# Moving the key and value tables of the second attention into the first attention

## The diff under test

Only ORDER changes. L.0 goes from behind G0a.0 to behind Sl.2, ahead of the transpose of the attention output of block 0 (A5a.0). T.0 and T.1, which stood between the up and down projections of block 1, go directly behind the output projection of block 0 (A5b.0), ahead of A2.1. Every other piece keeps its place in the list; no instruction is added or dropped.

```diff
-    ... A1.1.4 Sl.8 A1.1.5 Sl.2
-    Sl.5 A5a.0 A5b.0 A2.1 A3.1.4 F0s.0 F0a.0 A3.1.0 F0b.0 ...
+    ... A1.1.4 Sl.8 A1.1.5 Sl.2 L.0
+    Sl.5 A5a.0 A5b.0 T.0-1 A2.1 A3.1.4 F0s.0 F0a.0 A3.1.0 F0b.0 ...
...
-    F0d.1 D.1.0 U.1.3 G0a.0 L.0 D.1.1 G0c.0 U.1.4 D.1.2 T.0 U.1.5 G0d.0 R.1.0 U.1.6 R.1.1 D.1.3 T.1 U.1.7 R.1.2
+    F0d.1 D.1.0 U.1.3 G0a.0 D.1.1 G0c.0 U.1.4 D.1.2 U.1.5 G0d.0 R.1.0 U.1.6 R.1.1 D.1.3 U.1.7 R.1.2
```

More of the change, by code:

```diff
@@ L51 @@
     A0s.0 P.0 A0a.0 K.0 A0b.0 Sh.0 W0.0 A1.0.0-1 Sh.1 A1.0.2-3 Sh.2 A1.0.4-5 A2.0 A0s.1 A3.0.4 Sl.3 A0a.1 Sl.7
-    Sl.0-1 Sl.6 Sl.4 A3.0.0 A0b.1 A3.0.1-2 V.0 Y.0 A3.0.3 A1.1.0-1 A4.0 A1.1.2-3 A4t.0 A1.1.4 Sl.8 A1.1.5 Sl.2
-    Sl.5 A5a.0 A5b.0 A2.1 A3.1.4 F0s.0 F0a.0 A3.1.0 F0b.0 A3.1.1 F0c.0 A3.1.2-3 F0g.0 A4.1 U.0.0 A4t.1 A5a.1
+    Sl.0-1 Sl.6 Sl.4 A3.0.0 A0b.1 A3.0.1-2 V.0 Y.0 A3.0.3 A1.1.0-1 A4.0 A1.1.2-3 A4t.0 A1.1.4 Sl.8 A1.1.5 Sl.2 L.0
+    Sl.5 A5a.0 A5b.0 T.0-1 A2.1 A3.1.4 F0s.0 F0a.0 A3.1.0 F0b.0 A3.1.1 F0c.0 A3.1.2-3 F0g.0 A4.1 U.0.0 A4t.1 A5a.1
     F0h.0 U.0.1 D.0.0 A5b.1 U.0.2 F0s.1 F0d.0 U.0.3 D.0.1-2 F0a.1 U.0.4 F0b.1 D.0.3 F0c.1 U.0.5-6 R.0.0-2 F0e.0
-    F0g.1 R.0.3 D.0.4-5 U.0.7 F0h.1 Rb.0 U.0.8 D.0.6 R.0.4-5 U.1.0 R.0.6 D.0.7-8 R.0.7-8 F2.0 G0s.0 U.1.1-2
-    F0d.1 D.1.0 U.1.3 G0a.0 L.0 D.1.1 G0c.0 U.1.4 D.1.2 T.0 U.1.5 G0d.0 R.1.0 U.1.6 R.1.1 D.1.3 T.1 U.1.7 R.1.2
[L57 to L60, removed]
+    F0g.1 R.0.3 D.0.4-5 U.0.7 F0h.1 Rb.0 U.0.8 D.0.6 R.0.4-5 U.1.0 R.0.6 D.0.7-8 R.0.7-8 F2.0 G0s.0 U.1.1-2 F0d.1
+    D.1.0 U.1.3 G0a.0 D.1.1 G0c.0 U.1.4 D.1.2 U.1.5 G0d.0 R.1.0 U.1.6 R.1.1 D.1.3 U.1.7 R.1.2 F0e.1 D.1.4 U.1.8
+    D.1.5 R.1.3 O.0.0 D.1.6 Rb.1 R.1.4 G0b.0 Ot.0 R.1.5-6 D.1.7-8 R.1.7-8 F2.1 G0s.1 O.0.1 G1.0.0 G0a.1 G1.0.1
+    Pk.0.0 O.0.2 O.0.4 G0c.1 G1.0.2 O.0.3 G0d.1 G1.0.3 Pk.0.1 G1.0.4 Pk.0.2 N.0 Pk.0.3-4 G2a.0 O.1.0 G0b.1 Ot.1
+    G2b.0 G1.1.0 O.1.1 G2c.0 O.1.2 Pk.1.0 O.1.3 G1.1.1 G3a.0 Pk.1.1 G1.1.2 O.1.4 Pk.1.2 G3b.0 G1.1.3 G3s.0 G1.1.4
+    Pk.1.3 G3c.0 Pk.1.4 G2a.1 G3d.0 G2b.1 G2c.1 G3a.1 G3b.1 G3s.1 G3c.1 G3d.1
 """
```

## What the kernel has to compute

```python
x = x + tanh(g_xattn[0]) * xattn0(layernorm(x), ctx)       # softmax attention, 16 heads of 8, 154 keys
x = x + tanh(g_ffn[0])   * moe(layernorm(x))               # router, 8 experts and a shared one, 128 -> 512 -> 128
x = x + tanh(g_xattn[1]) * xattn1(ctx, ctx, layernorm(x))  # deformable: each query and head reads 5 places
x = x + tanh(g_ffn[1])   * (layernorm(x) @ W[idx] + b[idx])

def xattn1(k, v, q, mask, ...):
    K, V = k @ Wk.T + bk, v @ Wv.T + bv                    # depend on ctx alone: the tables of the change
    off = (q @ Wq.T + bq) @ Woff.T + boff
    sign_lens = (1 - mask).sum(-1) - 1.0                   # depends on the mask alone: the lengths
    loc_x = mod(ref + off + loc, sign_lens)
    ix = ((loc_x / (key_len - 1) * 2 - 1 + 1) * key_len - 1) / 2
    i0 = floor(ix); i1 = i0 + 1; dx = ix - i0
    sk = 0.5 * ((1 - dx) * K[i0] + dx * K[i1])             # 0 where the index is outside
    sv = 0.5 * ((1 - dx) * V[i0] + dx * V[i1])
    attn = softmax(q_heads / sqrt(8) . sk)
    return (attn . sv) @ Wo.T + bo
```

## Where the time went without the edit

| what | value |
|---|---|
| time, median of 3 runs | 152.27 us (151.50 to 153.19) |
| the profiled execution: its time, its span | 151.15 us, 149.4 us |
| busy share: TensorE, VectorE, ScalarE, GpSimd | 71%, 62%, 37%, 18% |
| TensorE busy, 30 to 40, 40 to 50, 50 to 60, 60 to 70, 70 to 80, 80 to 90 us | 7.33, 9.74, 9.18, 10.00, 8.89, 9.97 of 10 us |
| granted TensorE clock, 38 to 39, 40 to 43, 44 to 50 us | 1.00, 0.50, 1.00 |
| granted TensorE clock, 88 to 92, 96 to 100 us | 1.00, 0.50 |
| lengths (L903 ends them), VectorE | 72.00 to 73.85 us |
| VectorE idle behind them, ended by TensorE's L555 | 0.58 us |
| TensorE, four matmul pairs of one table | 2.5 us |
| output projection of block 0 added to X (L794, VectorE) | 38.22 us |

### One profiled run, no edit

How to read it: one execution, slowest core, us unless ns; L and a number is a source line. 1 busy time by engine, 2 the same in 40 slices (tenths; PEclk the granted TensorE clock), 3 DMA queues, 4 the chain that set the end, 5 groups by cost and what they waited for, 6 DMA issues and landing times.

```text
span 149.4 us, 3034 instructions; the slowest of 8 cores (147.1 to 149.4 us)
## 1 busy us (share of the span) xinstructions
PE 105.7 (71%) x1137; PEld 81.1 (54%) x1137; DVE 92.1 (62%) x285; ACT 54.7 (37%) x150; POOL 27.4 (18%) x44
## 2 busy tenths in 40 slices
PE   6742929988599799999997995476581265960423
PEld 2241408855266689999866695465471264940212
DVE  3437879676624632577582262866978499789430
ACT  3070895612054758656638351111125020210000
POOL 7580039500104100410100000110056000100010
PEclk9996555999879999999999999655555567586555
DMA  5769999920000000000000599900029950000000
GB/s 133 131 132 342 302 238 279 230 64 0 0 4 0 2 4 0 0 4 0 7 0 11 111 202 241 309 19 4 11 92 236 355 201 0 7 0 18 0 0 18
DMA packets 11815, 13.84 MB, mean 93 GB/s; under 512 B 1927, under 2 KB 8728, under 8 KB 11801
## 3 DMA queue, kind: packets, MB, share of 16 engines
q1 hardware_dynamic: 11385, 13.26, 32.2%
q10 hardware_dynamic: 416, 0.39, 0.9%
HBM read 13.44 MB, written 0.21 MB: 91 GB/s over the span
## 4 chain that ended last, share of the span: by engine, by line
PE 29%; issue 28%; DVE 16%; DMA 12%; ACT 6%; SPq 5%; POOL 1%; POOLq 0%; DVEq 0%; ACTq 0%
PE DOWN L716 6%; DMA w1f<-in_w 6%; DMA OHR<-scratch_positions 5%; PE UP L706 5%; ACT W L439 3%; PE SUM L666 2%; PE SUM L664 2%; DVE OHM L1037 2%; PE MISC L549 2%; DVE cx L1073 2%; POOL rstd L340 1%; PE RING L639 1%; PE SUM L610 1%; PE RING L642 1%; SPq L283 1%
## 5 line engine op out<-in xcount | busy, mean ns | idle before, releaser
L485 ACT ACTIVATE hT<-UP,b1c 128x128 f32<-128x128 f32 x72 | 20.1, 372 | 8.7 <-PE UP L706 8.4
L340 POOL TENSOR_TENSOR rstd<-ve,mhalf 128x1 f32<-128x1 f32 x8 | 5.2, 655 | 86.8 <-DVE ve L778 86.8
L716 PE MATMUL DOWN<-W,hT 128*128 128x128 f32 x144 | 19.0, 280 | 0.0
L716 PEld LDWEIGHTS DOWN<-W,hT 128*128 128x128 f32 x144 | 17.1, 192 | 0.7 <-ACT hT L485 0.2
L743 PE MATMUL RING<-TAB,OHM 128*128 128x32 f16 x320 | 10.4, 188 | 9.6 <-issue 7.8
L743 PEld LDWEIGHTS RING<-TAB,OHM 128*128 128x128 f16 x320 | 10.2, 105 | 10.7 <-issue 8.3
L706 PE MATMUL UP<-xnTf,W 128*128 128x128 f16 x216 | 14.5, 219 | 0.0
L503 ACT ACTIVATE GV<-RING 128x256 f32<-128x256 f32 x10 | 3.8, 383 | 26.3 <-PE RING L746 26.3
L706 PEld LDWEIGHTS UP<-xnTf,W 128*128 128x128 f16 x216 | 13.1, 98 | 0.5
L746 PE MATMUL RING<-TAB,OHR 128*128 128x128 f16 x80 | 10.0, 306 | 0.0
L936 DVE TENSOR_REDUCE nmax<-RING 128x3 f32<-128x462 f32 (+1 forms) x12 | 6.8, 584 | 3.6 <-PE RING L624 2.9
(11 more groups left out here) (227 smaller groups left out, 219.3 us busy)
## 6 DMA issues: line engine op xcount, KB each, us to landing
OHM<-scratch_positions SPq DMA_DIRECT2D x10, 512.0 KB, 9.6
w1f<-in_w SPq DMA_DIRECT2D x3, 768.0 KB, 10.2
W<-in_w SPq DMA_DIRECT2D x3, 768.0 KB, 12.3
OHR<-scratch_positions SPq DMA_DIRECT2D x8, 160.0 KB, 6.8
W<-in_w SPq DMA_DIRECT2D x1, 512.0 KB
M<-in_mats SPq DMA_DIRECT2D x1, 440.5 KB
Wq<-in_wq ACTq DMA_DIRECT2D x1, 256.0 KB, 4.1
Wk<-in_wk SPq DMA_DIRECT2D x1, 256.0 KB, 4.8
```

Of the source, the lines that this page charges most:

```text
L340: pool.tensor_tensor(rstd[:, b], ve[:, b], mhalf[:], ALU.pow).then_inc(rstd_ready, 1)
L485: last = act.activation(hT[:, i % HSLOTS, chunk], UP[:, i % 2, chunk], ACT.Silu, scale=1.0 / W1SCALE, bias=b1c[:, piece[2] * NC + c:piece[ ...
L716: last = pe.matmul(o, hT[:, i % HSLOTS, c * T:(c + 1) * T], W2[:, e, c, :], start=(c == 0), stop=(c == NC - 1))
```

## Timing with the edit

Slower: a run takes 9.5% more time than it did.

The changed kernel took 166.69 us (median of 4 runs, 166.37 to 167.15) against 152.73 us (median of 4, 151.50 to 154.12) for the kernel before on the same chip: 1.0946 times as long, interval 1.0864 to 1.1027. Set beside the kernel before on another chip it took 166.45 us against 152.79 us, 1.0821 times (1.0746 to 1.0897). Some runs of any kernel fall into a slower state, and here, as in all that follows, a ratio compares fast runs alone while a median is of all runs. By the medians the change costs 14.0 and 13.7 us on the two chips, by the ratios 14.4 and 12.5 us; the prediction was 163.0 us, at most 166.0.

The account below looks back on a forecast made before the run. At the new place it took a chain of single steps through VectorE, TensorE and the exponentials as the bound; 10.7 + 2 - 1.8 = 10.9 us slower, 163.1 us; predicted 163.0 us, between 160.0 and 166.0 us.

Parts of the forecast that it names:

- Bound and place: Block 1 maxima transpose at 39.66 us waits for both tables' round trips, 10.7 us later; the dense stretch behind absorbs nothing.
- The round trips: Each table's whole trip through the PSUM bank shared with the maxima transpose delays that transpose: 4.0 and 4.9 us.
- The lengths: 1.85 us of small VectorE instructions ahead of the addition to X at 38.22 us, delaying it about 1.7 us.
- The clock: TensorE, idle half of this time, runs 5 us of table matmuls at clock 0.50: 1 to 4 us more, 2 taken.
- What comes back: Block 0 positions, ready at 78.18 us, were held by the table until their transposes at 80.03 us: 1.8 us returned.
- TensorE's other 2.5 us: Table work removed before the transfer of the positions; only lengthens TensorE's wait there, since VectorE waits until 92.84 us.
- The way to the other side: Round trips overlap statistics and maxima waits, TensorE gates block 1, 5 us return: about 150 us; faster by over 1%: 0.03.

## Looking back

### Why the prediction was wrong

**Main cause of the loss.** The two tables were put into a place where TensorE, ScalarE and VectorE all stand in one chain through one PSUM bank, directly ahead of the transpose of the maxima on which the rest of the first attention hangs. Their two round trips (TensorE's matmuls, the copy by ScalarE and the subtraction by VectorE) stood there uncovered, and the halved TensorE clock that came with the waiting stretched them. On one core (core 7, followed here) the stretch from the output projection of block 0 to the first up projection grew from 11.57 to 27.54 us, by 16.0 us: 1.6 us are the lengths, about 9.3 us the two round trips and the gaps around them at full clock, and 5.1 us the clock. With matmuls of zeros filling TensorE's waits in the same order, the clock stayed at 1.00 on six of the eight cores, that stretch took 21.3 us there, and the kernel 161.86 us (154.62 before on that chip). With only the tables moved the kernel took 163.99 and 163.46 us in two series (154.62 and 152.79 us before); with only the lengths moved 156.33 us (154.62 before). With the same table work of 5.0 us put in two other places, mostly under other work, and the lengths moved as well, it took 160.90 us (154.62 before). What is not separated is the shared bank from the written order: the transpose waited last for VectorE's split of the maxima, which stands behind the tables in the list whatever bank they use.

**Bound and place: right.** The prediction took the transpose of the maxima to wait for both tables, by the written order and the shared bank, and the dense stretch behind to have no slack. The transpose moved from 39.66 to 56.41 us on the core followed, and of the 16.0 us ahead of the expert layer only 1.9 us came back before the positions.

**The round trips, taken at 4.0 and 4.9 us as in the kernel before: right at full clock.** They took 6.07 and 7.07 us in the changed kernel, but 3.98 and 4.98 us when matmuls of zeros kept the clock at 1.00 in the same order.

**The lengths, taken to delay the addition to X by about 1.7 us: right as their own delay** (1.60 us at the addition to X; the kernel with only the lengths moved took 1.7 us more, with 0.1 to 3.2 us allowed by its interval). They had another effect that was not named: with the tables behind them they made the clock fall before the first table instead of within it, and the first round trip took 6.07 us for the 4.81 us of the kernel with only the tables moved. Up to the expert layer the lengths cost 3.0 us beside the moved tables (27.55 us for 24.6 us on the median core); of the whole time, with both kernels on one chip, 3.0 us by the medians and 1.7 us by the ratios.

**The clock: the term that failed, mis-sized.** The prediction gave the table matmuls at the halved clock 1 to 4 us and took 2. It was 5.1 us: 2.1 us in each round trip (6.07 for 4.0, 7.07 for 4.9), and 0.9 us in the exponentials behind, since from the transpose of the maxima to the first up projection 9.60 us became 10.52 us (on the median core 9.73 and 10.54). Two us would be right if about half of the table matmuls ran at the low clock, as the attention matmuls of the kernel before did, which had it only from 40 to a little over 43 us. Here all of them did on the core followed, and on the others but for core 6 and the first moments on core 1: TensorE was busy for 2.00 of 2 us from 44 to 46 us at a granted clock of 0.50, and 1.00 came back only at about 62 us. The 0.9 us behind the tables were in no term. That the clock is a cost of its own is shown by the matmuls of zeros: in the same order at 1.00 the way from the output projection to the transpose took 12.8 us instead of 17.0. The Trainium skill, TensorE: Matmul & The Clock Gate, section "Back-to-back issue gap", puts the distance between isolated matmuls at about twice as long at the low clock. The trace nearly agrees, with 1.15 us from pair to pair for 0.63 us.

With 5.1 us in place of 2 the prediction's sum is 10.7 + 5.1 - 1.8 = 14.0 us, so 166.3 us on its base; the 10.7 are the round trips and the lengths (10.6 by its own terms of 4.0, 4.9 and 1.7), the 1.8 what comes back. Measured were 14.0 us by the medians, and 14.4 and 12.5 us by the ratios of two chips. The closeness is partly luck: the core followed also had 1.7 us from its first loads and 1.0 us back from a shorter transfer at the end.

**What comes back, 1.8 us ahead of the transposes of the positions: right.** These transposes of the positions had been held by the table, and without it the stretch from the first up projection to them shrank by 1.88 us, from 30.77 to 28.89 us. TensorE's other 2.5 us gave nothing: the next gate was the transfer of the positions, for which VectorE waited as before (2.15 us for 2.68 us), and that stretch took 13.03 us for 12.81 us. TensorE's own wait behind that gate grew from 1.99 to 4.68 us, as the prediction had it.

**The way to the other side, round trips hidden under other work and about 150 us: not taken.** Nothing overlapped with the round trips, and TensorE did not gate block 1. The result, 166.69 us, lies 0.7 us above the range of 160.0 to 166.0 us, whose upper edge allowed the clock about 5 us in all; it was drawn too near.

### What to carry to other kernels

Work that is "free" because it needs only early inputs isn't free in a chain of engines that wait for each other. Before moving a piece, count its round trip over all engines that share its buffer, not its time on one engine, and look for a place where each of them has other work in the meantime: the same pieces, tables and lengths, cost 12.5 to 14.4 us in the one place and 6 to 7 us in the other, on different chips. Where the engines would wait for each other, price TensorE's work at the low clock to the end of the waiting stretch and into the one behind.

### What the runs showed of the hardware that was not expected

- A busy TensorE did not always get its clock back. In the kernel before, TensorE began the attention matmuls at 40.26 us at 0.50 and had 1.00 from about 43.3 us on. In the changed kernel the eight table matmuls, busy without a gap from 42.02 to 46.66 us, did not bring it back, and the same attention matmuls, begun at 57.07 us, had it only from about 62.0 us on. With the tables alone moved, the clock even fell in the middle of such a table, at about 40.5 us, behind a pause of 0.54 us before the table, with TensorE busy for 1.46 of 2 us from 38 to 40 us and for 2.00 of 2 us from 40 to 42 us. The Trainium skill, TensorE: Matmul & The Clock Gate, section "What's actually happening", has the clock follow how busy the engine has been of late; the busy share of these rows alone does not foretell it. Whether the kind of matmul matters was not tried.
- 26 matmuls of zeros in TensorE's waits of the changed kernel kept the clock at 1.00 on six cores to the end of the first attention. On cores 4 and 7 it fell between 52 and 53 us in the same program, and cost these cores 3.0 us (24.3 for 21.3 us). The slowest core sets the time, so such a filling can be relied on only in part.
- One kernel stood at 1.0946 and 1.0821 of the same kernel before on two chips, 1.2 in a hundred apart, with intervals that overlap only a little.
